# Turning and ternary preparation of the feed-forward weights moved out of one place between two stages of a one-core attention kernel

### What does this kernel compute?

```python
def _bitlinear(x, w_latent):
    scale = jnp.clip(jnp.mean(jnp.abs(w_latent), axis=1, keepdims=True), 1e-05, None)
    tern = jnp.clip(jnp.round(w_latent / scale), -1.0, 1.0)
    w = w_latent + (tern - w_latent)
    return x @ (w * scale).T
# w_fc (1024, 256), w_proj (256, 1024), u (1024, 16), v (16, 256), fast_b (16, 16)
h = _bitlinear(x, w_fc) + gate * (x @ v.T @ fast_b.T @ u.T)
r = jnp.maximum(h, 0.0)
return _bitlinear(r * r, w_proj)
...
x = x + _L0_xattn_ref(_layernorm(x, axis=-1), ctx_1024, ctx_1024, ...)
x = x + _L0_attn_ref(_layernorm(x, axis=-1), ...)
x = x + _L0_ffn_ref(_layernorm(x, axis=-1), ...)
```

### What does the change do?

w_proj is loaded early, and VectorE makes it ternary in ten parts that are laid between the tiles of batches 29 and 30 (`PREPARED`); only w_fc stays in the last batch, also in parts and without its first one. TensorE no longer turns weights in the attention. It turns them in eight pieces in the tail's fill, in two PSUM banks of the second stream, and ScalarE's eight copies go there with them. The low-rank product is made at tile 3 of the last batch instead of tile 6. The weights, and the small operands, lie in other parts of SBUF: w_fc in what held the split context of the even batches, the ternary scratch in the room of the turned w_proj. The rows of the last batch's keys are loaded behind w_fc on the same queue.

```diff
+PREPARED = {(NB - 3, 1): [(1, 0)], (NB - 3, 2): [(1, 1), (1, 2)], (NB - 3, 4): [(1, 3)], (NB - 3, 6): [(1, 4)],
+            (NB - 3, 8): [(1, 5)],
+            (NB - 2, 1): [(1, 6), (1, 7)], (NB - 2, 2): [(1, 8), (1, 9)], (NB - 2, 3): [(0, 0)]}
...
+        split0 = sb("split0", [P, NC * KPAD])
+        hid1 = split0[:, 0:NHC * GTOK].rearrange("p (h k) -> p h k", h=NHC)
+        third = 2 * NC * HID
+        natural = [split0[:, 0:NHC * D].rearrange("p (r n) -> p r n", n=D),
+                   ctx_w[:, third:third + NC * HID].rearrange("p (r n) -> p r n", n=HID)]
+        low = split0[0:16, NHC * D:NHC * D + HID + 17]
+        low_v = ctx_w[0:16, third + NC * HID:third + NC * HID + D]
+        prep = natural, low[:, 0:HID], low_v, low[:, HID:HID + 16], low[:, HID + 16:HID + 17]
...
+            in_split0 = [split0[:, NC * KPAD // 2 * i:NC * KPAD // 2 * (i + 1)].bitcast(F16)
+                         .rearrange("p (c k) -> p c k", c=NC) for i in range(2)]
+            cTh = [in_split0[0], sb2("cTh1", [P, NC, KPAD], F16)]
+            cTl = [in_split0[1], sb2("cTl1", [P, NC, KPAD], F16)]
...
-                for n in range(3, NB):
+                for n in range(3, NB - 1):
                     if n + 2 < NB:
                         load_ctx(fixed(n + 2))
                     load_rows(fixed(n))
                 sp.wait_ge(ctx_split, NB * NG)
-                sp.dma_start(nat[0], w["w_fc"].rearrange("(r p) n -> p r n", p=P)).then_inc(nat_in[0], 16)
-                sp.wait_ge(scored, (NB - 1) * 2 * KT)
                 sp.dma_start(nat[1], w["w_proj"].rearrange("(r p) n -> p r n", p=P)).then_inc(nat_in[1], 16)
-                sp.wait_ge(pv_done, (NB - 1) * KT)
-                for dst, name in ((low_u, "u_T"), (low_v, "v"), (fast, "fast_b"), (gate, "gate")):
-                    sp.dma_start(dst, w[name]).then_inc(low_in, 16)
+                sp.dma_start(low_v, w["v"]).then_inc(low_in, 16)
                 sp.dma_start(wo[:], w["w_o"].rearrange("(c p) n -> p c n", p=P)).then_inc(first_in, 16)
                 sp.dma_start(cols[:], w["cols"]).then_inc(first_in, 16)
+                sp.wait_ge(in_ring["V"], (NB - 1) * COUNT["V"])
+                sp.dma_start(nat[0], w["w_fc"].rearrange("(r p) n -> p r n", p=P)).then_inc(nat_in[0], 16)
+                for dst, name in ((low_u, "u_T"), (fast, "fast_b"), (gate, "gate")):
+                    sp.dma_start(dst, w[name]).then_inc(low_in, 16)
+                load_rows(fixed(NB - 1))
                 sp.wait_ge(first_in, 32)
...
-                act.wait_ge(ctx_split, NB * NG)
-                for b in range(4):
-                    k, i = b // 2, b % 2
-                    act.wait_ge(turned, b + 1)
-                    act.copy(wfc[:, k, 512 * i:512 * i + 512], ring[b][:, :]).then_inc(kept, 1)
-                for b in range(4):
-                    act.wait_ge(turned, 4 + b + 1)
-                    act.copy(wfp[:, 2 * b:2 * b + 2, :],
-                             ring[b][:, :].rearrange("p (h d) -> p h d", h=2)).then_inc(kept, 1)
...
-                def ternary():
...
+                def ternary_part(m, part):
+                    r, n = shapes[m]
+                    before = 0 if m == 1 else 23
+                    if part == 0:
                         dve.wait_ge(nat_in[m], 16)
                         dve.tensor_reduce(mean[m], nat[m], AX.X, ALU.add, apply_absolute_value=True).then_inc(terned, 1)
+                        return
+                    if part == 1:
+                        dve.wait_ge(terned, before + 1)
                         dve.tensor_scalar(scale[m], mean[m], 1.0 / n, 1e-5, ALU.mult, ALU.max).then_inc(terned, 1)
+                        dve.wait_ge(terned, before + 2)
                         dve.reciprocal(inv[m], scale[m]).then_inc(terned, 1)
+                        return
+                    q, late = divmod(part - 2, 2)
+                    own = min(n, 512)
+                    rows_here = [(q * 512 // n + i, q * 512 % n) for i in range(512 // own)]
+                    k = len(rows_here)
+                    done = before + 3 + q * (3 + 2 * k)
+                    w_all = nat[m].rearrange("p r n -> p (r n)")[:, 512 * q:512 * q + 512]
+                    u = tern[q % 2]
+                    if not late:
                         dve.wait_ge(terned, done)
-                        if m == 0:
-                            low_rank()
+                        for i, (row, at) in enumerate(rows_here):
+                            dve.tensor_scalar(u[:, own * i:own * i + own], nat[m][:, row, at:at + own],
+                                              inv[m][:, row:row + 1], -1.0, ALU.mult, ALU.max).then_inc(terned, 1)
+                        dve.wait_ge(terned, done + k)
+                        dve.tensor_scalar(u, u, 1.0, MAGIC, ALU.min, ALU.add).then_inc(terned, 1)
+                        return
+                    dve.wait_ge(terned, done + k + 1)
+                    dve.scalar_tensor_tensor(u, u, MAGIC, w_all, ALU.subtract, ALU.subtract).then_inc(terned, 1)
+                    dve.wait_ge(terned, done + k + 2)
+                    dve.tensor_tensor(u, u, w_all, ALU.add).then_inc(terned, 1)
+                    dve.wait_ge(terned, done + k + 3)
+                    for i, (row, at) in enumerate(rows_here):
+                        dve.tensor_scalar(nat[m][:, row, at:at + own], u[:, own * i:own * i + own],
+                                          scale[m][:, row:row + 1], None, ALU.mult).then_inc(terned, 1)
...
+                        for m, part in PREPARED.get((q.n - 1, t), ()):
+                            ternary_part(m, part)
...
-                ternary()
+                low_rank()
+                for part in range(1, 10):
+                    ternary_part(0, part)
                 select(fixed(NB - 1))
                 finish(fixed(NB - 1), sc[0])
...
-                def turn_w_fc(b):
...
-                        if q is None and t == KT // 2:
+                        if q is None and t == 3:
                             low_rank()
-                        if q is None and t >= KT - 4:
-                            turn_w_fc(t - (KT - 4))
...
-                pe.wait_ge(terned, 12 + 2 * NHC + 2 * NC)
-                for b in range(4):
-                    pe.wait_ge(kept, b + 1)
-                    for h in range(2):
-                        for o in range(NC):
-                            last = pe.transpose(ring[b][:, D * h + P * o:D * h + P * o + P],
-                                                nat[1][:, o, P * (2 * b + h):P * (2 * b + h) + P], ident[:])
...
+        def turning(b):
+            return ps[TRING + (0, 2)[b % 2]]
...
+                def keep_turned(b):
+                    act.wait_ge(w_turned, b + 1)
+                    if b < 4:
+                        k, i = b // 2, b % 2
+                        act.copy(wfc[:, k, 512 * i:512 * i + 512], turning(b)[:, :]).then_inc(w_kept, 1)
+                    else:
+                        h = 2 * (b - 4)
+                        act.copy(wfp[:, h:h + 2, :], in_two(turning(b))).then_inc(w_kept, 1)
                 def entry(s, g):
+                    if (s, g) == (0, 0):
+                        keep_turned(0)
+                        keep_turned(1)
                     affine(s, g, "Z1", 0)
                 def first(s, g):
+                    keep_turned(2)
+                    keep_turned(3)
                     keys(s, g)
+                    keep_turned(4)
+                    keep_turned(5)
                     exp_pair(s, g, 4)
                     log(s, g)
                     values(s, g)
                     exp_pair(s, g, 11)
+                    keep_turned(6)
+                    keep_turned(7)
                     entry(1, 0)
                     before_weight(s, g)
...
+                def turn_weights(b):
+                    if b >= 2:
+                        pe.wait_ge(w_kept, b - 1)
+                    bank = turning(b)
+                    if b < 4:
+                        k, i = b // 2, b % 2
+                        pe.matmul(bank[:, :], low_v[:, P * k:P * k + P], mix[:, 512 * i:512 * i + 512],
+                                  start=True, stop=False, skip_group_check=True)
+                        for h in range(4):
+                            last = pe.matmul(bank[:, P * h:P * h + P], natural[0][:, 4 * i + h, P * k:P * k + P], ident[:],
+                                             start=False, stop=(h == 3), skip_group_check=True)
+                    else:
+                        for h in range(2):
+                            for o in range(NC):
+                                at = P * (2 * (b - 4) + h)
+                                last = pe.transpose(bank[:, D * h + P * o:D * h + P * o + P],
+                                                    natural[1][:, o, at:at + P], ident[:])
+                    last.then_inc(w_turned, 1)
                 def entry(s, g):
                     project(s, g)
```

(68 more changed lines are left out.)

### What does the profiler show before the change?

One profiled execution on the slowest core, in us unless ns is written; L12 is line 12 of the kernel. 1 busy time (PEld: TensorE's weight loads), 2 busy tenths in 40 slices (PEclk: granted clock), 3 DMA queues, 4 the chain that ended last, 5 costly groups with the idle time before them and its releaser, 6 DMA issues. The chain is left out here.

```text
span 1640.8 us, 54137 instructions
## 1 busy us (share of the span) xinstructions
PE 1545.2 (94%) x23612; PEld 1146.0 (70%) x23612; DVE 1047.4 (64%) x2140; ACT 964.9 (59%) x1713; POOL 282.1 (17%) x229
## 2 busy tenths in 40 slices
PE   5989999999999999999999999999997489999997
PEld 3557777776767777777776777777775378888886
DVE  5476666666666666666666666666667656666651
ACT  3456666666666666666666666666653345545442
POOL 4441111122211111112221111111100101111100
PEclk9989999999999999999999999999998789999998
DMA  6434444444444444444544444444331200000000
GB/s 204 141 112 120 117 115 120 113 109 141 108 105 105 118 117 115 118 112 112 137 113 105 105 115 116 116 118 118 70 88 37 77 1 7 7 7 7 7 7 13
DMA packets 84251, 150.70 MB, mean 92 GB/s; under 512 B 41744, under 2 KB 50208, under 8 KB 84016
## 3 DMA queue, kind: packets, MB, share of 16 engines
q1 hardware_dynamic: 82896, 146.65, 33.8%
q10 hardware_dynamic: 1120, 0.59, 0.1%
HBM read 64.29 MB, written 4.19 MB: 42 GB/s over the span
## 5 line engine op out<-in xcount | busy, mean ns | idle before, releaser
L782 DVE TENSOR_REDUCE mx<-ring 128x1 f32<-128x512 f32 x768 | 487.3, 683 | 229.8 <-PE ring L928 229.4
L735 ACT ACTIVATE PR<-sc 128x512 f32<-128x512 f32 (+1 forms) x832 | 451.1, 598 | 96.6 <-PE sc L956 92.5
L672 POOL TENSOR_TENSOR cTl<-ctx_w,cTh 128x1024 f16<-128x1024 f32 x120 | 198.8, 1656 | 872.5 <-ACT cTh L698 861.1
L956 PEld LDWEIGHTS sc<-QS,KS 128*128 128x128 f16 (+1 forms) x3328 | 217.7, 99 | 60.8 <-issue 2.3
L956 PE MATMUL sc<-QS,KS 128*128 128x128 f16 (+1 forms) x3328 | 256.1, 220 | 1.8 <-ACT PR L735 0.9
L972 PE MATMUL out_ps<-PR,V 128*32 128x64 f32 x13312 | 252.6, 222 | 4.6 <-issue 1.8
L193 DVE SCALAR_TENSOR_TENSOR Kl<-ring,bk_c,Kh 128x512 f16<-128x512 f32 x240 | 152.1, 634 | 159.5 <-ACT Kh L188 159.5
L928 PE MATMUL ring<-KS,QS 96*128 96x512 f16 x768 | 251.3, 383 | 2.7 <-DVE mx L782 2.7
L972 PEld LDWEIGHTS out_ps<-PR,V 128*32 128x32 f32 x13312 | 205.9, 110 | 64.9 <-ACT PR L735 34.6
L200 ACT COPY V<-ring 128x512 f32<-128x512 f32 (+1 forms) x217 | 120.4, 555 | 192.3 <-PE ring L181 192.3
L188 ACT ACTIVATE Kh<-ring,bk_c 128x512 f16<-128x512 f32 x240 | 143.0, 596 | 149.0 <-PE ring L166 143.7
(11 more groups left out here) (186 smaller groups left out, 1681.2 us busy)
## 6 DMA issues: line engine op xcount, KB each, us to landing
ctx_w<-in_ctx_T SPq DMA_DIRECT2D x32, 1601.0 KB, 7.6
KS<-Kh SPq DMA_DIRECT2D x512, 100.1 KB, 2.2
KS<-Kl SPq DMA_DIRECT2D x256, 100.1 KB, 2.2
QS<-q_rows SPq DMA_DIRECT2D x192, 16.0 KB, 1.9
xN<-in_x SPq DMA_DIRECT2D x4, 512.0 KB, 10.6
out_dram<-res SPq DMA_DIRECT2D x8, 256.0 KB, 2.1
q_rows<-qh SPq DMA_DIRECT2D x2, 512.0 KB, 2.6
q_rows<-ql SPq DMA_DIRECT2D x2, 512.0 KB, 3.1
```

Source lines behind the costliest of these rows:

```text
L672: pool.tensor_tensor(cTl[n % 2][:, :, w], ctxT[n % 2][:, :, w], cTh[n % 2][:, :, w], ALU.subtract).then_inc(ctx_split, 1)
L735: act.activation(PR[p_buf(b, t)][0:m, 512 * (j % 2):512 * (j % 2) + 512], sc[j % SC][0:m, :], ACT.Exp).then_inc(exped, 1)
L782: dve.tensor_reduce(mx[:, p, g:g + 1], bank[:, :], AX.X, ALU.max).then_inc(out_ring["B"], 1)
L956: last = pe.matmul(sc[j % SC][0:r, P * i:P * i + P], KS[b.par][:, p, P * t:P * t + r], QS[b.n % 3][:, p, :], start=True, stop=True)
```

### How long did it take before?

| | before |
|---|---|
| time, median of 3 | 1643.61 us (1643.29 to 1645.2) |
| profiled execution, its time and its span | 1642.6 us, 1640.8 us |
| PE (TensorE matmul) busy | 1545.2 us, 94% |
| DVE (VectorE) busy | 1047.4 us, 64% |
| ACT (ScalarE) busy | 964.9 us, 59% |
| one exponential of ACT over 128x512 (L735), two for a tile of keys | 598 ns |
| 1200 to 1210 us, in batch 30 of 0 to 31: PE busy, DVE busy | 9.90 us, 4.36 us |
| 1210 to 1220 us: PE busy, DVE busy | 10.00 us, 7.29 us |
| 1300 to 1310 us, in the tail's fill: PE busy, DVE busy, granted clock | 1.04 us, 8.73 us, 0.60 |

### What was predicted before the run?

With TensorE's wait for VectorE gone, ScalarE's exponentials were to pace the last batch: 1643.6 - 17.4 (last batch) - 0.5 (copies) + 3 (batches 29, 30) + 3.5 (fill) = 1632.2 us; predicted 1632.0, range 1626.5 to 1637.5.

### Faster or slower?

Run time went up by 0.67%.

| | before | after |
|---|---|---|
| time, median of 4 | 1643.45 us | 1652.45 us |
| ratio to before, 95% interval | | 1.0067, 1.0047 to 1.0087 |
| profiled execution, its time and its span | 1642.6 us, 1640.8 us | 1651.99 us, 1650.2 us |
| PE, DVE, ACT busy | 1545.2, 1047.4, 964.9 us | 1546.0, 1050.7, 965.1 us |
| batch 29, from one selection on VectorE to the next | 37.0 us | 57.5 us |

The kernel is 0.67% slower. TensorE is busy 0.8 us longer over the whole span, so nearly all of the 9.4 us by which the span grew is time in which it stood idle. The marks of the table are the starts of `tensor_scalar(s_sel, even, ...)`, once a batch: 1169.38, 1206.40, 1237.84 and 1274.52 us before, 1168.70, 1226.16, 1263.27 and 1282.38 after.

What follows compares the result with a forecast made beforehand.

Steps and rivals of the forecast that it cites:

- one term, 3 us: Batches 29 and 30: VectorE's bursts on w_proj and w_fc's reduction show through the four-bank ring; 3 us allowed.
- VectorE has room there: Batches 29 and 30: VectorE was busy only 4.36 and 7.29 us of 10, so most added work would be hidden.
- its path to the other side: Clock at half through the fill, 12 us later, and all VectorE's 16 us showing in batches 29, 30: 1654 us; slower: 0.03.
- The last batch: End of attention: without TensorE's wait and w_fc turnings, ScalarE's 1.2 us a tile sets the pace; 17.4 us saved.
- The fill: Start of the tail: weight turnings, w_proj copies and slower projections together cost 3.5 us.
- The first projections: Tail's fill: TensorE idles some 4 us after the last products, so slower projections may add 1 us.
- two turnings ahead of the transposes of z: Tail's fill: two w_fc turnings lie in TensorE's 4.03 us wait for the first z, costing about nothing.
- two behind them: Tail's fill: two w_fc turnings lie in a gap of 3.18 us, about 1 us too much.
- the copies of w_proj ahead of the first exponential: Tail's fill: copies of w_proj's first pieces wait for the value matmuls ahead of the first exponential; some 1.5 us.
- The copies between the attention and the tail: End of the attention: the weight copies there go away, gaining 0.5 us.

### Why was the prediction wrong?

The prediction was 1632.0 us, 0.7% faster, with a range of 1626.5 to 1637.5; the kernel took 1652.45 us against 1643.45.

**The main cause.** In batch 29 VectorE waited 15.75 us for the load of w_proj, in the middle of its in-order program, and TensorE stood 16.72 us behind the full ring, the four PSUM banks that VectorE helps to empty. The load was issued only at 1186.4 us, as the queue first issued 24 loads of key rows and 6 of query rows, from 1166.9 us on. With the load alone moved ahead of those, batch 29 fell from 57.5 to 43.0 us and the kernel from 1.0067 to 0.9977 of the time before. TensorE was idle 14.8 us less in the batch (3.7 us instead of 18.5) and busy about as long in both kernels (39.4 and 39.0 us), so the 14.5 us are idle time and not slow matmuls. With the load left where it was and VectorE's work on w_proj moved behind its landing, the wait was gone as well and the ratio 0.9939.

**The step that failed.** For all that batches 29 and 30 lose, the prediction had one term, 3 us, on the ground that "VectorE has room there". The two batches cost 26.1 us. The term missed the wait for the load altogether and put VectorE's work too low.

**What the prediction left out.** It had nothing for the wait, and its path to the other side named only a slow clock and VectorE's work. It took a load that stands early in the program for one that is there in time, and never asked what stood ahead of it. The trace before had it: the same 30 issues held the queue from 1167.62 to 1188.0 us, while the part that needs w_proj stood at tile 1, near 1176. The end of those issues at 1188 and the 5.3 us in which w_proj's load landed there give 1193, so a wait of some 17 us could have been worked out. The Trainium skill, DMA: Bandwidth & Descriptors, section Rules for kernel authors, says to issue a DMA early and wait on its semaphore late; the runs agree with both halves, as each alone took the wait away.

**VectorE's work, mis-sized.** The prediction allowed 3 us for the w_proj parts and w_fc's reduction. They cost 10.9 us with the load early (43.0 + 36.3 against 37.0 + 31.4 us), and leaving w_proj's parts out then gave 11.9 us. Of the 10.9 us, TensorE was idle 6.4 us more, and busy 4.5 us longer with the same work, at a clock of 0.96 and 0.95 instead of 1.00 (1.5 us longer in a kernel with the parts of batch 30 one to a slot, where the clock stayed at 1.00); the prediction had no clock term for these batches. It read room from the busy share of 10 us windows. Of VectorE's 12.6 idle us in batch 29, 3.99 lie in one gap, ahead of the first maxima, and the others are of 1.6 us or less. The parts stood just behind the long gap, where each delay of a maximum can hold TensorE, busy 36.8 of 37.0 us. With the first parts placed in the long gaps, the others spread out and the load early, the two batches took 70.2 us, 1.8 more than before, and the kernel 0.9930 of the time before, which is the gain that was forecast. So 3 us was a fair size for another placement, and not for this one.

**The last batch, right.** The prediction took 17.4 us out by running it at ScalarE's pace, with its end near that of VectorE's work on w_fc; it fell from 36.7 to 19.1 us, 17.6 us, and to 19.1 or 19.2 us in every run. The two ends lie close, as forecast, and in the changed kernel VectorE's is the later one: the last products end at 1281.55 us, and VectorE goes from w_fc (first row below) straight to the selection of these products at 1282.38 us (second row).

```profile
1281.85 0.62 DVE L871 TENSOR_SCALAR split<-ctx_w 128x256 f32<-128x256 f32 x2
1282.38 0.35 DVE L813 TENSOR_SCALAR s_sel<-out_ps,half 128x128 f32<-128x128 f32 x1
```

**The fill, right in size and partly by luck.** 3.5 us were forecast, 3.0 us measured up to the end of the first recurrence. Two misses cancelled. The first projections, forecast to lose 1 us to a slow clock, lost 2.4 (6.12 us at a clock of 0.60 instead of 3.69 us at 1.00). The keys, for which nothing was forecast, came 1.9 us sooner behind the start of their projections, at full clock (the projections took 5.34 us instead of 7.60). The other terms held: two turnings ahead of the transposes of z cost 0.1 us (forecast: about nothing), two behind them 0.4 (forecast: 1), and the copies of w_proj ahead of the first exponential 1.6 (forecast: 1.5; VectorE's wait for it is 2.06 us instead of 0.47); 0.3 us came behind it. The copies between the attention and the tail gave 0.7 us, where 0.5 was forecast.

**The sum.** The last batch gave 17.6 us and the copies 0.7, the fill cost 3.0, and the two batches cost 26.1 (20.4 and 5.7): 10.8 us slower. The stretch ahead of batch 29 was 0.7 us shorter and the tail behind the fill 0.8, which leaves 9.3 of the 9.4 us by which the span grew (1640.8 to 1650.2 us). The forecast had 3 us in place of 26.1; the other three terms (17.4, 0.5 and 3.5) were each within 0.5 us. That its path to slower came to 1654 us, near the 1652.45 measured, is chance: that path had 12 us from the fill, which cost 3.0, and all of VectorE's 16 us, and it had no wait for a load.

**What stays open.** The load landed in 5.3 us once it was issued behind the 30 others, and in 4.8 us when it was issued ahead of them, so its own transfer was not what held it back. No run issued it from another engine's queue, so it isn't shown why the 30 issues take 19.5 us, whether by the issuing itself or by transfers that the queue still has under way.

### What carries over to other kernels?

Work that moves to an earlier place takes its operands along: read in the queue's own timeline when the load is issued there, what stands ahead of it and what that waits for, before the work is priced. On an engine that also empties buffers for a full one, idle time counts only where it lies: put extra work in the gap that is there, and not behind it, and in pieces shorter than the buffers cover. A wait for a load in the middle of such a program stops both engines: here it was 15.75 us in VectorE and 16.72 us in TensorE.

### What did the runs show of the hardware?

Issuing had a price of its own on SyncE's queue, and not in the order of size: a load of 1 KB issued in 0.42 us, a key-row load of 100 KB mostly in 0.6, and one of 1 MB in 0.43 us, landing in 5.3. The 30 issues of key and query rows took 19.5 us.

A short stall can cost more than its length through TensorE's clock, and not always. Two kernels with the same program in batch 29 had the same three waits there (1.15, 0.21 and 0.30 us for the ring). In one the granted clock over the 5 us around them was 0.68, in the other 1.00, and the batch took 43.0 and 41.4 us, with TensorE idle 3.65 us in both:

```profile
1200.00:1205.00 5.00, 4.12 (x20) 2.10 (x21) 3.32 (x10) 1.05 (x3) 0.00 (x0) 0.68 0.01 3
```

```profile
1202.20:1207.20 5.00, 4.10 (x33) 2.08 (x37) 3.94 (x10) 2.03 (x5) 0.00 (x0) 1.00 0.01 3
```

A clock of 0.68 is a mean over the stretch of the two levels, 1.2 and 2.4 GHz. The Trainium skill, TensorE: Matmul & The Clock Gate, section Part 1, says that the throttled state is the default and activity releases it; the rows of the first kernel agree, as the clock fell behind waits of TensorE and came back under the work that followed. What made the clock of the second stay up is not shown.
